# General code of VectorE and TensorE moved from behind the attention to the middle of the FFN's usual code

### Which function is being tuned?

```python
x = x + xattn(layernorm(x), ctx_1024, mask)   # 16 heads over 1024 keys, masked softmax, @ wo + bo
x = x + mamba(layernorm(x))                   # in-projection, causal conv of 4 taps, silu, scan, gate, out-projection
x = x + ffn(layernorm(x))                     # q, k, v of 16 heads; a similarity test picks the keys of each query; softmax; @ W_proj + b_proj
```

```python
sim = (qg_n[None, None] * q_n).sum(-1).mean(-1)
sim = (sim - sim.min()) / (sim.max() - sim.min())
pos = sim > 0.9
logits = jnp.einsum('bqhd,bkhd->bhqk', q * scale, k)
# softmax over the positive keys and over the negative keys, each query takes its own kind
```

### What does the change do?

On VectorE and TensorE the code from the test to the FFN's masks becomes a block "usual way", placed directly behind the test, and the test falls through into it. The general code is placed behind this block. The usual way ends in a branch over the general code to "attention", the rest of the FFN: on VectorE behind `keys3()` (the third layer's keys), on TensorE behind the transposes of the scores. The general way, when it is taken, branches back to the usual one. ScalarE, GpSimd and the DMA queue keep their test. The number of unread transposes behind TensorE's scores goes from 56 to 6.

```diff
-        WARM = 56
+        WARM = 6
...
-            with dve.If(general > 0):
+            dve.br_lt(general, 1, on_true="dve_usual_way", on_false="dve_general_way")
+            with nc.body("dve_usual_way", valid_engines=[dve.engine]):
+
+                dve.wait_ge(ln_std_ready, 2 * NT)
+                dve.reciprocal(rstd[:, :], std[:, :]).then_inc(ln_rstd, NT)
+                for t in range(NT):
+                    ln_apply(1, t, XN2)
...
+                keys3()
+                dve.br("dve_attention")
+
+            with nc.body("dve_general_way", valid_engines=[dve.engine]):
                 general_way()
-
-            dve.wait_ge(ln_std_ready, 2 * NT)
-            dve.reciprocal(rstd[:, :], std[:, :]).then_inc(ln_rstd, NT)
-            for t in range(NT):
-                ln_apply(1, t, XN2)
...
-            keys3()
+                dve.br("dve_usual_way")
+
+            nc.switch_bb("dve_attention")
...
-            with pe.If(general > 0):
+            pe.br_lt(general, 1, on_true="pe_usual_way", on_false="pe_general_way")
+            with nc.body("pe_usual_way", valid_engines=[pe.engine]):
+
+                pe.wait_ge(w3_in, W3_ALL)
+                ln_transposes(1, XN2)
...
+                for j in range(PAIRS):
+                    pe.transpose(psS[0][:, P * j:P * j + P], flat[:, P * j:P * j + P], ident)
+                pe.transpose(ps_s3reg, STR3, ident).then_inc(s3_mm, 1)
+                pe.br("pe_attention")
+
+            with nc.body("pe_general_way", valid_engines=[pe.engine]):
                 general_way()
...
+                pe.br("pe_usual_way")
+
+            nc.switch_bb("pe_attention")
             for _ in range(WARM):
```

More of the change, by code:

```diff
@@ L1266, in general_way @@
                 leave_general(dve)
-            with dve.If(general > 0):
-                general_way()
-            dve.wait_ge(ln_std_ready, 2 * NT)
-            dve.reciprocal(rstd[:, :], std[:, :]).then_inc(ln_rstd, NT)
-            for t in range(NT):
-                ln_apply(1, t, XN2)
[L1275 to L1300, removed]
@@ L1319, in _ @@
[L1319 to L1373, removed]
@@ L1374, in _, with add_mixer @@
[L1374 to L1377, removed]
-            keys3()
+            dve.br_lt(general, 1, on_true="dve_usual_way", on_false="dve_general_way")
[4 more added lines that the diff above has]
+                    ln_apply(1, t, XN2)
+                dve.tensor_tensor(qsq, qg, qg, ALU.mult).then_inc(qg_step, 1)
+                for g in range(NT // 2):
+                    ln_low(1, g)
+                dve.wait_ge(qg_std, 1)
+                dve.reciprocal(qgn, qgn).then_inc(qg_step, 1)
+                dve.wait_ge(qg_step, 2)
+                dve.scalar_tensor_tensor(qgn, qgn, 1.0 / H, qg, ALU.mult, ALU.mult).then_inc(qg_step, 1)
+                dve.wait_ge(qg_step, 3)
+                dve.wait_ge(c3_ready, 6)
+                dve.tensor_tensor(qgs.rearrange("p c k h -> p c (k h)"), hs2.rearrange("p c k h -> p c (k h)"),
+                                  qgn.unsqueeze(2).broadcast_to([P, NC, 2 * SIMROWS]), ALU.mult).then_inc(qg_step, 1)
+                dve.tensor_copy(hsel32[:, :].rearrange("p (c h) -> p c h", c=2 * NC),
+                                blk.unsqueeze(1).broadcast_to([P, 2 * NC, HC])).then_inc(qg_step, 1)
+                for c in CONV_DVE:
+                    for n in range(2):
+                        dve.wait_ge(tap_last, 2 * c + n + 1)
+                        ps, cv = conv_rows(c, n)
+                        for k in range(TAPS - 1):
+                            back = TAPS - 1 - k
+                            if k > 0:
+                                dve.wait_ge(conv_step, conv_done(c, n) - (TAPS - 1) + k)
+                            dve.scalar_tensor_tensor(cv[:, :, back:], ps[:, :, 0:S - back], tap_weight(c, k), cv[:, :, back:],
+                                                     ALU.mult, ALU.add).then_inc(conv_step, 1)
+                dve.wait_ge(aexp_ready, 1)
+                dve.tensor_scalar(a_neg[:, :], a_exp[:, :], -1.0, None, ALU.mult).then_inc(a_ready, 1)
+                dve.wait_ge(abs_ready, 1)
+                dve.tensor_scalar(t_relu, x_delta, 0.0, None, ALU.max).then_inc(ssm_step, 1)
+                dve.wait_ge(dbl_mm, 3)
+                dve.tensor_copy(dBx, x_first).then_inc(ssm_step, 1)
+                dve.wait_ge(ssm_step, 2)
+                dve.tensor_tensor(du, dBx, x_B, ALU.mult).then_inc(ssm_step, 1)
+                dve.wait_ge(sp_step, 1)
+                dve.tensor_tensor(delta, t_ln, t_relu, ALU.add).then_inc(delta_ready, 1)
+                dve.wait_ge(delta_ready, 1)
+                dve.wait_ge(ssm_step, 3)
+                dve.tensor_tensor(dBx, delta, du, ALU.mult).then_inc(ssm_step, 1)
+                dve.wait_ge(dA_ready, 1)
+                dve.memset(dA.rearrange("p (b s) -> p b s", s=S)[:, :, 0:1], 0.0).then_inc(ssm_step, 1)
+                dve.wait_ge(ssm_step, 5)
+                dve.tensor_tensor_scan(hs, dA, dBx, 0.0, ALU.mult, ALU.add).then_inc(ssm_step, 1)
+                dve.wait_ge(ssm_step, 6)
+                dve.tensor_tensor(hC, hs, x_C, ALU.mult).then_inc(ssm_step, 1)
+                dve.wait_ge(xcs_ready, EC)
+                for n in range(2):
+                    cols = slice(HALF * n, HALF * n + HALF)
+                    dve.wait_ge(y_mm, n + 1)
+                    for c in range(EC):
+                        dve.scalar_tensor_tensor(CV[:, c, cols], XCS[:, c, cols], vec[:, V_D + c:V_D + c + 1],
+                                                 psS[1][:, cols], ALU.mult, ALU.add).then_inc(y_step, 1)
+                        if c % 2 == 0:
+                            dve.wait_ge(y_step, EC * n + c + 1)
+                            dve.wait_ge(z_ready, EC * n + c + 1)
+                            dve.tensor_tensor(CV[:, c, cols], CV[:, c, cols], Z[:, c, cols], ALU.mult).then_inc(y_even, 1)
+                def add_mixer(t):
+                    dve.wait_ge(out2_mm, t + 1)
+                    dve.tensor_tensor(X[:, t, :], X1[:, t, :], out_bank[t], ALU.add).then_inc(x2_ready, 1)
+                first, second = range(NT // 2), range(NT // 2, NT)
+                for t in first:
+                    add_mixer(t)
+                    if t > 0:
+                        dve.wait_ge(x2_ready, t)
+                        ln_stats(2, t - 1)
+                    if t > 1:
+                        ln_aggregate(2, t - 2)
+                dve.wait_ge(x2_ready, len(first))
+                ln_stats(2, first[-1])
+                ln_aggregate(2, first[-2])
+                ln_inverse(2, 0)
+                ln_aggregate(2, first[-1])
+                for t in first:
+                    if t > 0:
+                        ln_inverse(2, t)
+                    ln_apply(2, t, XN3)
+                for t in second:
+                    add_mixer(t)
+                    dve.wait_ge(x2_ready, t + 1)
+                    ln_stats(2, t)
+                    if t == second[1]:
+                        ln_inverse(2, t - 1)
+                    if t == second[2]:
+                        ln_apply(2, t - 1, XN3)
+                    ln_aggregate(2, t)
+                    if t == second[1]:
+                        ln_apply(2, t - 1, XN3)
+                        ln_inverse(2, t)
+                    if t == second[2]:
+                        ln_low(2, 0)
+                        ln_low(2, 1)
+                        ln_inverse(2, t)
+                        ln_apply(2, t, XN3)
+                ln_inverse(2, NT - 1)
+                ln_apply(2, NT - 1, XN3)
+                for g in (2, 3):
+                    ln_low(2, g)
+                keys3()
+                dve.br("dve_attention")
@@ L1787, in _ @@
-            for u in range(2 * EC):
-                if u == 3:
-                    pe.wait_ge(qg_std, 1)
-                project_in(xc_bank[u], P * (u // 2), u % 2, xc_mm, 2 * (u + 1) if u < 2 else None)
-            pe.wait_ge(wx_ready, 4)
-            pe.wait_ge(conv_step, conv_done(0, 1))
-            pe.wait_ge(tap_ready, 2 * (TAPS - 1))
-            project_x(0)
-            z_unit(0)
-            project_x(1)
-            project_x(2)
-            project_x(3)
-            z_unit(1)
-            z_unit(2)
@@ L1828, in _ @@
-            for c in range(EC):
-                for t in range(4):
-                    project_out(t, c)
-            for t in range(4, NT):
-                for c in range(EC):
-                    project_out(t, c)
-                if t == NT - 2:
-                    ln_transposes(2, XN3, (0, 1))
-            ln_transposes(2, XN3, (2,))
-            def queries3(n):
-                for c in range(NC):
-                    in_parts(ps_q3[NC * n + c], (wqkvh, wqkvl), slice(P * c, P * c + P), slice(HALF * n, HALF * n + HALF),
-                             4 + 2 * (n + 1)).then_inc(q3_mm, 1)
@@ L1844, in _ @@
-            pe.wait_ge(w3_split, 2 * NC + 2)
-            queries3(0)
-            for c in range(NC):
```

(169 more changed lines are left out.)

38 lines of the change are left out of this document (removed).

### What does the profiler show before the change?

One profiled execution on the slowest core, in us unless ns is written; L12 is line 12 of the kernel. 1 busy time (PEld: TensorE's weight loads), 2 busy tenths in 40 slices (PEclk: granted clock), 3 DMA queues, 4 the chain that ended last, 5 costly groups with the idle time before them and its releaser, 6 DMA issues.

```text
span 255.7 us, 5787 instructions; the slowest of 8 cores (251.5 to 255.7 us)
## 1 busy us (share of the span) xinstructions
PE 224.4 (88%) x2131; PEld 179.2 (70%) x2131; DVE 190.4 (74%) x626; ACT 157.9 (62%) x429; POOL 102.7 (40%) x105
## 2 busy tenths in 40 slices
PE   0775999979999999999879998099899999999695
PEld 0434688768888888888678786098548888859663
DVE  3478849997888989999989787286854989626903
ACT  3234449897888889988858963067977403543210
POOL 0030309886596539857820001401970430430400
PEclk9996899999999999999979999869999999999957
DMA  6999353025220272212000000300000000000000
GB/s 145 271 251 303 107 130 82 3 85 130 79 85 1 86 206 64 64 62 64 4 0 4 1 3 5 129 3 0 0 3 0 1 3 1 0 3 0 3 0 21
DMA packets 7875, 15.33 MB, mean 60 GB/s; under 512 B 1440, under 2 KB 4768, under 8 KB 7840
## 3 DMA queue, kind: packets, MB, share of 16 engines
q1 hardware_dynamic: 7840, 14.89, 20.5%
HBM read 14.75 MB, written 0.13 MB: 58 GB/s over the span
## 4 chain that ended last, share of the span: by engine, by line
PE 58%; DVE 19%; ACT 7%; issue 6%; DMA 3%; POOL 3%; SPq 1%; POOLq 0%; DVEq 0%
PE psT L1561 9%; PE psOK L1500 9%; PE psOK L1508 7%; PE psOK L1575 5%; PE psS L1545 4%; PE psS L1758 4%; DMA arena<-wk 3%; DVE arena L1299 3%; PE psT L1758 2%; PE psOK L1596 2%; DVE stat L941 2%; PE psOK L1583 2%; PE psOK L1758 2%; PE psT L1477 2%; DVE arena L953 1%
## 5 line engine op out<-in xcount | busy, mean ns | idle before, releaser
L743 ACT ACTIVATE arena<-arena 128x256 f32<-128x256 f32 x112 | 55.4, 500 | 0.7 <-DVE arena L1049 0.7
L1049 DVE CUSTOM_DVE_ANT_0 arena<-psS,arena 128x256 f32<-128x256 f32 x128 | 46.5, 419 | 3.6 <-issue 3.6
L540 POOL TENSOR_TENSOR cl<-arena,ch 128x1024 fp32r<-128x1024 f32 x8 | 20.8, 2602 | 41.0 <-DVE ch L995 41.0
L751 ACT COPY arena<-psT 128x512 f32<-128x512 f32 x64 | 33.7, 578 | 3.3 <-PE psT L1561 3.2
L1561 PE MATMUL psT<-cst,arena 128*128 128x128 f32 x256 | 34.2, 277 | 0.5 <-ACT arena L751 0.5
L1561 PEld LDWEIGHTS psT<-cst,arena 128*128 128x128 f32 x256 | 30.0, 143 | 3.1 <-ACT arena L751 0.8
L590 POOL TENSOR_TENSOR arena<-arena,cst 128x256 f32<-128x256 f32 x16 | 11.0, 687 | 39.2 <-DVE arena L1055 39.0
L1477 PE MATMUL psT<-cst,arena 128*128 128x128 f32 x32 | 7.1, 387 | 17.9 <-DVE arena L953 17.9
L1508 PE MATMUL psOK<-wvh,ch 128*128 128x256 f32 x64 | 20.1, 314 | 2.1 <-DVE KL L1032 2.1
L743 ACT ACTIVATION_READ_ACCUMULATOR arena<-arena 128x1 f32 x112 | 21.5, 192 | 0.0
L1575 PE MATMUL psOK<-arena 128*32 128x128 f32 x512 | 20.7, 279 | 0.0
(11 more groups left out here) (242 smaller groups left out, 581.6 us busy)
## 6 DMA issues: line engine op xcount, KB each, us to landing
arena<-ctx_tail SPq DMA_DIRECT2D x8, 512.0 KB, 4.3
win_then_head<-mask_head SPq DMA_DIRECT2D x8, 384.0 KB, 4.1
arena<-mask_tail SPq DMA_DIRECT2D x8, 256.0 KB, 7.2
X<-x SPq DMA_DIRECT2D x4, 256.0 KB, 6.5
win_then_head<-winT SPq DMA_DIRECT2D x1, 1024.0 KB, 13.8
arena<-wqkv SPq DMA_DIRECT2D x1, 768.0 KB, 4.4
late_weights<-woutT SPq DMA_DIRECT2D x1, 512.0 KB, 15.1
arena<-wq SPq DMA_DIRECT2D x1, 256.0 KB, 6.7
```

The source lines that it names most:

```text
L540: pool.tensor_tensor(cl[h][:, :, :], ctx_t[h], ch[h][:, :, :].bitcast(F32), ALU.subtract).then_inc(cl_ready, 1)
L743: act.activation(SM[g % 2][:, k, :], SM[g % 2][:, k, :], ACT.Exp, bias=least(g, k), scale=-1.0, accum_out=sums[:, g % 4, k:k + 1]).then_in ...
L751: act.copy(PT[g % 2][:, 2 * h:2 * h + 2].rearrange("p k t q -> p (k t q)"), psT[h][:, :]).then_inc(pt_ready, 1)
L1049: dve.tensor_tensor_reduce(SM[g % 2][:, k, :], ps_s[k][:, TAIL * (g % 2):TAIL * (g % 2) + TAIL], msk_b[s % 2][:, TAIL * j:TAIL * j + TAIL] ...
```

### How fast was the old version?

| | |
|---|---|
| time, median of 3 runs | 258.19 us (257.99, 258.19, 262.27) |
| span of the profiled execution, slowest core | 255.7 us (cores: 251.5 to 255.7) |
| TensorE busy | 224.4 us, 88% |
| VectorE busy | 190.4 us, 74% |
| ScalarE busy | 157.9 us, 62% |
| GpSimd busy | 102.7 us, 40% |
| chain that ended last | PE 58%, DVE 19%, ACT 7%, issue 6% |
| mean granted TensorE clock of the slowest core | 0.947 |

### What did the forecast say?

Around the test neither arithmetic nor data was taken to bound the kernel, but VectorE's jump over the general code (4.98 us of "issue"). Sum: 258.2 - 5.7 + 0.3 = 252.8 us, range 251.0 to 255.3.

### Did it help?

Change in run time: -1.5%.

| | before | changed |
|---|---|---|
| time, median of 4 runs each | 258.09 us (257.71 to 262.27) | 253.66 us (253.32 to 254.10) |
| ratio, 95% interval | | 0.9852 (0.983 to 0.9875) |
| span of the profiled execution, slowest core | 255.7 us | 251.4 us |
| spans of the cores | 251.5 to 255.7 us | 249.3 to 251.4 us |
| mean granted TensorE clock, slowest core | 0.947 | 0.939 |

The kernel became 1.5% faster: by the ratio about 3.8 us (1.48% of 258.09), with 3.2 to 4.4 us by the interval. The two medians lie 4.43 us apart, at the upper end of it. The forecast was a gain of 5.4 us (5.7 - 0.3) and a time of 252.8 us.

The account below looks back on a forecast made before the run.

Parts of the forecast that it names:

- The reciprocal starts 4.5 us earlier: VectorE behind the test: with the fall-through the reciprocal starts near 160.5 us instead of 165.02, 4.5 us earlier.
- TensorE stands idle with the jump: TensorE before the second layer: idle 5.80 us along with VectorE's jump; the gap should shrink to about 1.3 us.
- The transposes take no longer than VectorE needs, and the projection gains another 1.2 us, 5.7 us in all: Transposes before the first projection: at full clock they only follow VectorE's rows; 1.2 us more, about 5.7 us together.
- The clock stays full in a gap of 1.3 us: TensorE before the second layer's transposes: its clock stays full, as it did over 3 us into the earlier kernel's gap.
- Both jumps are hidden in the FFN: FFN: VectorE's jump falls in a 4.65 us gap, TensorE's in 6.28 us from 233.86; neither should delay the end.
- Six transposes cost 0.3 us: TensorE in the FFN: idle after six unread transposes, its clock may fall a few us sooner; 0.3 us lost.
- The case against, 254.7 us: 5 us jumps, VectorE's overrunning by 0.5, low clock to the end, GpSimd's constants awaited: 3.5 us remain; within 2%, chance 0.42.

### Why was the prediction right in direction and range, and 1 to 1.6 us too bold?

The measured outcome, 253.66 us after 258.09 (ratio 0.9852), has one main cause: VectorE no longer jumps over the general code in front of the second layernorm. Its reciprocal began 4.88 us behind ScalarE's standard deviations before and 0.40 us behind them after: 4.48 us. Moving VectorE's code alone removed that wait on every core, and the one execution in which all clocks were above 0.94 took 254.44 us, on another chip; moving TensorE's code alone left the reciprocal 4.68 to 5.91 us late. The time, 0.9 us above the forecast 252.8, lies in the stated range, but the gain of 1.5% is within the 2% that had the lesser chance, 0.42; more than 2% had 0.56.

**"The reciprocal starts 4.5 us earlier": right.** It did, by 4.48 us.

**"TensorE stands idle with the jump": right about the gap.** When VectorE's jump alone was gone, TensorE's first transpose began 1.53 to 2.29 us after zero (the start of ScalarE's standard deviations) instead of 5.89 or more, with TensorE's test still in place. The prediction says nothing of TensorE's own jump there. Its kept test showed up later, as 0.2 to 1.8 us of "issue" before the last transposes of the group on most cores, and on seven of 16 cores ScalarE's fourth copy of the projection out of PSUM (its fourth evacuation) then came at 13.8 us or later, where the full change has it by 12.2. So TensorE's half of the move is worth something too. How much of the gained time is its, no run separates.

**"The transposes take no longer than VectorE needs, and the projection gains another 1.2 us, 5.7 us in all": this is the step that failed.** It took VectorE's need from the kernel before, where the eight tiles took 0.41 us each. There GpSimd had finished its constants before VectorE resumed. With VectorE 4.5 us earlier the two overlap, and one of the eight tiles takes 1.34 us, beside a GpSimd copy of 1.04 us. TensorE then stood idle 0.85 us a second time, and on six of eight cores its clock fell to 1.2 GHz for 3.4 us. On the slowest core the projection began 5.49 us after zero instead of 9.73: 4.24 us gained, not 5.7. With the copy moved behind the tiles it began at 4.00 or 4.01 us on all cores, which is 5.7 us earlier; all tiles took 0.41 us, the clock stayed full, and the fourth evacuation came at 9.8 us instead of 12.2. The size of the missed term: 0.9 us by the long tile (two cores of the changed kernel kept their clock, and their fourth evacuation came at 10.69 us) and another 1.2 to 1.5 us by the clock on the other six. Delaying the 768 KB transfer of weights instead left the tile as long, so it was GpSimd and not the DMA.

The Trainium skill, "SBUF — State Buffer", section "Who interferes with whom", describes a pair of ports that VectorE and GpSimd take in turns, held for a whole instruction, with tensor_scalar among the operations that can contend. The trace agrees with that as far as it goes: the lengthened tile began 0.03 us after the copy and ended 0.33 us after the copy's end, and none of the others lost anything. Which mode VectorE was in is not visible here.

**"The clock stays full in a gap of 1.3 us": wrong on six of eight cores,** because there were two gaps, of 1.33 and 0.85 us. With the second one removed it was right on every core.

**"Both jumps are hidden in the FFN": right for the waits.** VectorE's gap there is 4.70 us after 4.65, ended by ScalarE's result in both. TensorE's jump shows as 1.73 us of "issue", and its next needed transpose comes 4.7 us later. From the clock it is not hidden: the clock falls to 1.2 GHz around this jump, some 72 us after zero, where in the kernel before it stayed full until 82.5 us or later.

**"Six transposes cost 0.3 us": right against the kernel before on its slowest cores, partly by luck, and misleading as to what is at stake.** The stretch from the norms to the last addition took 24.21 us on the slowest core before and 24.44 after. Four cores of the kernel before had needed only 22.6 to 23.1 us, and after the change none did; the slowest core set the time both times. With 56 transposes put back behind the new jump, TensorE stayed busy until the probabilities came, the clock was down for 3.4 us instead of 15 and more, and two cores with a mean clock of 0.97 and more needed 22.45 and 22.76 us. So the cut from 56 to 6 gives away 1.4 to 2.0 us that the moved jump had made available.

**The case against, 254.7 us: near the mark for half a reason.** The measured time lies about midway between it and the forecast. It let the second layer start earlier and then wait for GpSimd's constants. Nobody waited for them; making them held VectorE up. Its low clock through the masks to the end did occur, but the slowest cores of the kernel before had 10 us of it as well, so it cost 0.23 us there. Its other terms, a jump of 5 us wherever it stands and 0.5 us lost by VectorE in the FFN, did not occur.

**Why 5 us.** In the kernel before, VectorE's jump was taken at 160.0 us, just after a 768 KB transfer was issued at 159.4. With the transfer issued later, the same jump cost 3.03 us instead of 4.98. The trace points to the reason, though it does not name the engine that a packet serves. The first 8 KB packet of instructions behind the jump starts 2.69 to 3.66 us after zero in the kernel before, when 86% to 97% of the transfer's bytes are through, and 0.74 to 1.02 us after zero with the transfer out of the way; on every core the reciprocal follows it by 1.9 to 2.4 us. The Trainium skill, "Runtime: NRT & Kernel Launch", section "Instruction fetch mechanics", says that a taken branch to code outside the window already loaded forces a DMA fetch before execution goes on. The trace agrees: instruction packets appear behind the jump, and the reciprocal waits until about 2 us after the first of them. How far the distance of the target matters, no run here tells.

What stays open: the time of the changed kernel with 56 transposes, and with both repairs together, in executions with a clock above 0.94 on all cores. One such execution with the copy moved took 251.88 us, 1.8 us less than the changed kernel's median; the trace shows 2.4 us for the slowest core, but it is a single execution on another chip.

### What carries over to other kernels?

A branch over rarely used code costs microseconds on the engine whose next row everyone waits for; put the rare code where that engine has a gap longer than the jump, and keep a large transfer from being issued just ahead of the jump (issued later, it left a jump of 3.03 us instead of 4.98). When a wait on the path is removed, list what the other engines do in the stretch that now slides underneath: here a 1 us GpSimd copy that had been harmless took back 0.9 us and, through TensorE's clock, another 1.2 to 1.5 on six of eight cores. Fillers that keep TensorE's clock up belong behind its jump and should reach to the work they are for; here, cut from 56 to 6, they left 15 us and more of the last stage at half clock.

### What was not expected of the hardware?

- The same jump over the same code: 4.98 us of "issue" with a 768 KB transfer in flight, 3.03 us without; TensorE's in the FFN showed 1.73 us. The first packet of instructions behind the jump starts 2.69 to 3.66 us after zero with the transfer in flight and 0.74 to 1.02 us without, and the reciprocal follows it by 1.9 to 2.4 us in both.
- TensorE's jump in front of the second layer cost at most 0.8 us at its first transpose, stood 0.2 to 1.8 us in "issue" before the last transposes of the group, and on six of 16 cores came with 6.8 us at 1.2 GHz.
- One VectorE tile of eight took 1.34 us instead of 0.41 beside a GpSimd copy of 1.04 us, while the seven beside GpSimd's memsets and smaller copies or none kept their 0.40 to 0.41 us.
- After idle stretches of 1.33 and 0.85 us with 0.6 us of transposes between them, the granted clock fell to 1.2 GHz on six of eight cores and stayed full on two, in the same execution.
